# Moving the negated mean and part of the low split of a convolution input from VectorE to GpSimd in a four-layer graph kernel

**Profile.** How to read it: one execution, slowest core, us unless ns; L and a number is a source line. 1 busy time by engine, 2 the same in 40 slices (tenths; PEclk the granted TensorE clock), 3 DMA queues, 4 the chain that set the end, 5 groups by cost and what they waited for, 6 DMA issues and landing times.

```text
span 1056.9 us, 21365 instructions
## 1 busy us (share of the span) xinstructions
PE 1018.2 (96%) x7014; PEld 919.4 (87%) x7014; DVE 961.6 (91%) x3212; ACT 739.1 (70%) x1839; POOL 658.5 (62%) x970
## 2 busy tenths in 40 slices
PE   5999999999999999999999999999999999999975
PEld 4888898898999888899889899888889988989965
DVE  5768999999999999999999999999999999999887
ACT  4565777777767776777767777777677777677654
POOL 6755666656666666666666666666665665666452
PEclk9999999999999999999999999999999999999999
DMA  6100111100111110111110111111011111011000
GB/s 204 32 21 1 31 41 41 42 17 25 41 41 41 41 39 4 40 41 41 41 41 14 29 41 42 41 41 35 7 41 41 41 41 41 3 39 31 11 11 21
DMA packets 69293, 37.95 MB, mean 36 GB/s; under 512 B 2368, under 2 KB 68544, under 8 KB 69184
## 3 DMA queue, kind: packets, MB, share of 16 engines
q1 hardware_dynamic: 69184, 36.59, 12.0%
HBM read 28.19 MB, written 8.39 MB: 35 GB/s over the span
## 4 chain that ended last, share of the span: by engine, by line
PE 76%; DVE 14%; POOL 3%; ACT 3%; issue 3%; DMA 0%; SPq 0%; DVEq 0%; POOLq 0%; ACTq 0%
PE banks L1667 17%; PE banks L1669 15%; PE banks L1668 15%; PE banks L1679 8%; PE banks L1673 6%; PE banks L1843 3%; PE banks L1844 3%; PE banks L1845 3%; PE banks L1880 3%; PE banks L1879 3%; DVE SL L1153 2%; DVE Q L1226 2%; DVE banks L1228 2%; ACT banks L783 2%; DVE SL L1152 1%
## 5 line engine op out<-in xcount | busy, mean ns | idle before, releaser
L1667 PE MATMUL banks<-SH,WHI 128*128 128x256 f32 x576 | 178.3, 310 | 5.7 <-DVE SL L1153 5.7
L1668 PE MATMUL banks<-SL,WHI 128*128 128x256 f32 x576 | 164.6, 286 | 0.0
L1669 PE MATMUL banks<-SH,WLO 128*128 128x256 f32 x576 | 164.3, 285 | 0.0
L701 ACT ACTIVATE XH<-X,NR,RS 128x128 f32<-128x128 f32 x256 | 105.4, 483 | 24.3 <-POOL NR L492 24.2
L1667 PEld LDWEIGHTS banks<-SH,WHI 128*128 128x128 f32 x576 | 109.0, 189 | 11.2 <-issue 11.1
L1668 PEld LDWEIGHTS banks<-SL,WHI 128*128 128x128 f32 x576 | 109.3, 190 | 0.1
L1669 PEld LDWEIGHTS banks<-SH,WLO 128*128 128x128 f32 x576 | 108.9, 189 | 0.0
L488 POOL TENSOR_TENSOR VE<-MV,EPS 128x4 f32<-128x4 f32 (+1 forms) x98 | 19.9, 203 | 141.7 <-DVE NM L1115 141.7
L490 POOL TENSOR_TENSOR RS<-VE,MHALF 128x4 f32<-128x4 f32 (+1 forms) x98 | 98.8, 1008 | 7.7
L1107 DVE BATCH_NORM_STATS2 ST<-X 128x6 f32<-128x128 f32 x384 | 83.3, 279 | 1.2
L1668 PE MATMUL banks<-SL,SUMH 128*128 128x256 f32 x256 | 73.5, 287 | 0.0
(11 more groups left out here) (201 smaller groups left out, 3693.1 us busy)
## 6 DMA issues: line engine op xcount, KB each, us to landing
X<-in_x SPq DMA_DIRECT2D x32, 256.0 KB, 4.3
ADJ<-in_adj SPq DMA_DIRECT2D x32, 256.0 KB, 4.5
ADJT<-in_adjT SPq DMA_DIRECT2D x32, 256.0 KB, 3.0
out<-OUT SPq DMA_DIRECT2D x31, 256.0 KB, 3.4
X<-in_split_w SPq DMA_DIRECT2D x1, 512.0 KB, 6.2
WSTAGE<-in_split_w SPq DMA_DIRECT2D x1, 512.0 KB, 7.0
X3M<-in_split_w SPq DMA_DIRECT2D x1, 512.0 KB, 7.8
OUT<-in_split_w SPq DMA_DIRECT2D x1, 512.0 KB, 8.7
```

The source lines that it names most:

```text
L701: last = aa(dst[:, j], src[:, j], func, scale=scale[:, j:j + 1], bias=bias[:, j:j + 1])
L1667: mm(o, wh, hi, start=start, stop=False)
L1668: mm(o, wh, lo, start=False, stop=False)
L1669: return mm(o, wl, hi, start=False, stop=stop)
```

**Old kernel.**

| | before |
|---|---|
| median of three runs | 1058.49 us (1058.36 to 1060.69) |
| the profiled execution | 1058.73 us, span 1056.9 us |
| PE busy | 1018.2 us, 96% |
| DVE busy | 961.6 us, 91% |
| ACT busy | 739.1 us, 70% |
| POOL busy | 658.5 us, 62% |
| chain that ended last | PE 76%, DVE 14%, POOL 3%, ACT 3%, issue 3% |

**Computes.**

```python
h = jnp.maximum(_layernorm(x, axis=-1), 0.0)
x = x + _L0_gnn_ref(h, adj, ...)      # normalised adjacency times (h W)
h = jnp.maximum(_layernorm(x, axis=-1), 0.0)
x = x + _L1_gnn_ref(h, adj, ...)      # convolutions, Gaussian messages, GRU
h = jnp.maximum(_layernorm(x, axis=-1), 0.0)
x = x + _L2_gnn_ref(h, adj, ...)      # attention, left/self/right, a layer norm inside
h = jnp.maximum(_layernorm(x, axis=-1), 0.0)
x = x + _L3_gnn_ref(h, adj, ...)      # gated mix of two graph filters
...
# in layer 1
h = jax.nn.relu(_bn(_conv1d(xc, conv1_w, 0), ...))
h = _bn(_conv1d(h, conv2_w, 8), ...)           # 17 taps
x_conv = jnp.transpose(jax.nn.relu(h + xc), (0, 2, 1))
```

**Change tried.** Three things are edited. The negated mean is made by GpSimd from the finished mean, in one operation a layer norm instead of two on VectorE. The low parts of the two difference rows (576 of the 864 columns of SL) are made by GpSimd in a new operation `cdL`, for which TensorE's `cv0` waits by a semaphore of its own; VectorE keeps the odd row. And the order of the calls is a new one on TensorE, VectorE, ScalarE and GpSimd, in the head, the loop and the tail; the dummy matmuls `warm` in the head and the tail are changed in number too.

```diff
+            def negated_mean(k, g):
+                p = g.slot % 2
+                pp.tensor_scalar(NM[k][:, p, g.own], MV[k][:, p, g.own, 0], -1.0, None, ALU.mult)
...
             def rstd(k, g):
                 pp.tensor_tensor(VE[k][:, p, g.own], MV[k][:, p, g.own, 1], EPS[:, 0:4][:, g.own], ALU.add).then_inc(p_ve[k], 1)
+                negated_mean(k, g)
...
+            def cdL(g):
+                pool.wait_ge(a_c1H, g.n + 1)
+                pp.tensor_tensor(SL[:, 1:3], CD[:], SH[:, 1:3].bitcast(F32), ALU.subtract).then_inc(p_cdL, 1)
...
             def stats(k, g, src):
-                dve.wait_ge(v_st[k], g.n * 2 + 1)
-
-                vv.tensor_scalar(NM[k][:, p, g.own], ST[k][:, g.own, 1], -0.5, None, ALU.mult).then_inc(v_st[k], 1)
+                dve.wait_ge(v_st[k], g.n + 1)
                 for j in g.graphs:
-                    vv.bn_aggr(MV[k][:, p, j], ST[k][:, j])
-                dve.wait_ge(v_st[k], g.n * 2 + 2)
-                return vv.scalar_tensor_tensor(NM[k][:, p, g.own], ST[k][:, g.own, 4], -0.5, NM[k][:, p, g.own], ALU.mult,
-                                               ALU.add)
+                    last = vv.bn_aggr(MV[k][:, p, j], ST[k][:, j])
+                return last
...
             def c1L(g):
                 dve.wait_ge(a_c1H, g.n + 1)
-                vv.tensor_tensor(SL[:, 0], parity(C1, 1), SH[:, 0].bitcast(F32), ALU.subtract)
-                vv.tensor_tensor(SL[:, 1:3], CD[:], SH[:, 1:3].bitcast(F32), ALU.subtract).then_inc(v_c1L, 1)
+                vv.tensor_tensor(SL[:, 0], parity(C1, 1), SH[:, 0].bitcast(F32), ALU.subtract).then_inc(v_c1L, 1)
...
             def cv0(g):
                 pe.wait_ge(v_c1L, g.n + 1)
+                pe.wait_ge(p_cdL, g.n + 1)
                 conv2(g, 0)
```

More of the change, by code:

```diff
@@ L276, in build @@
         p_ve, p_pw, p_rs = [[sem(f"p_{s}{k}") for k in range(5)] for s in ("ve", "pw", "rs")]
-        (p_keep, p_sc0, p_adji, p_cd, p_xb, p_dl, p_di, p_hsd, p_d23, p_lnw, p_lnb) = [sem("p_" + s) for s in
-                   "keep sc0 adji cd xb dl di hsd d23 lnw lnb".split()]
+        (p_keep, p_adji, p_cd, p_xb, p_dl, p_di, p_hsd, p_d23, p_lnw, p_lnb, p_cdL) = [sem("p_" + s) for s in
+                   "keep adji cd xb dl di hsd d23 lnw lnb cdL".split()]
         def row_of(name):
@@ L588, in head @@
                 cd(nth(0))
+                cdL(nth(0))
                 pw0(nth(1))
                 adji(nth(1))
-                copy_lsr()
                 xb(nth(1))
                 rs1(nth(1))
+                adji(nth(2))
+                copy_lsr()
+                cd(nth(1))
+                cdL(nth(1))
+                pw0(nth(2))
+                rs2(nth(0))
                 xb(nth(2))
+                pw0(nth(3))
+                rs1(nth(2))
+                dl(nth(0))
+                di(nth(0))
                 shift_row()
[L596 to L605, removed]
                 hsd(nth(0))
                 cd(nth(2))
+                cdL(nth(2))
+                adji(nth(3))
                 rs4(nth(0))
+                xb(nth(3))
                 lnw(nth(0))
@@ L621, in one_step @@
                 cd(c)
+                cdL(c)
                 rs4(e)
@@ L625, in one_step @@
                 lnw(e)
+                lnb(e)
                 rs2(d)
-                lnb(e)
+                xb(b)
                 rs3(e)
-                xb(a)
+                rs1(b)
             def tail():
-                rs1(nth(29))
+                xb(nth(30))
                 di(nth(27))
@@ L868, in head @@
                 h1Te(nth(0))
+                sum_high(0)
                 c1(nth(0))
+                c1H(nth(0))
                 sum_high(1)
-                c1H(nth(0))
                 sTe(nth(0))
@@ L907, in head @@
                 c1H(nth(2))
+                q2(nth(1))
                 r(nth(1))
                 z(nth(1))
+                nn(nth(1))
+                hp(nth(3))
                 ch(nth(0))
-                nn(nth(1))
                 sTe(nth(2))
-                u0e(nth(3))
-                exp(nth(2))
                 msgr(nth(2))
                 mE(nth(2))
+                exp(nth(2))
+                u0e(nth(3))
                 xh2(nth(1))
+                h2H(nth(1))
                 nmH(nth(2))
-                h2H(nth(1))
                 xh3(nth(0))
@@ L960, in one_step @@
                 c1(b)
+                q2(c)
                 c1H(b)
@@ L994, in tail @@
                 z(nth(29))
+                nn(nth(29))
                 fh(nth(27))
-                nn(nth(29))
                 ch(nth(28))
+                sTe(nth(30))
+                hp(nth(31))
+                gate(nth(27))
+                mE(nth(30))
+                u0e(nth(31))
+                exp(nth(30))
+                xh2(nth(29))
                 msgr(nth(30))
-                sTe(nth(30))
-                gate(nth(27))
-                hp(nth(31))
+                h2H(nth(29))
                 ex(nth(27))
[L1003 to L1007, removed]
                 nmH(nth(30))
@@ L1012, in tail @@
                 xh1(nth(31))
+                xcH(nth(30))
                 h3H(nth(28))
+                h1H(nth(31))
                 h1Te(nth(31))
-                h1H(nth(31))
-                xcH(nth(30))
                 c1(nth(31))
+                q2(nth(30))
                 c1H(nth(31))
-                q2(nth(30))
                 r(nth(30))
                 g3e(nth(28))
+                nn(nth(30))
                 z(nth(30))
-                nn(nth(30))
-                msgr(nth(31))
                 fh(nth(28))
                 ch(nth(29))
+                gate(nth(28))
                 sTe(nth(31))
-                gate(nth(28))
+                msgr(nth(31))
+                xh2(nth(30))
                 exp(nth(31))
-                xh2(nth(30))
                 mE(nth(31))
+                h2H(nth(30))
                 ex(nth(28))
-                h2H(nth(30))
-                xh3(nth(29))
+                nmH(nth(31))
                 simA(nth(30))
                 simB(nth(30))
-                nmH(nth(31))
-                q2(nth(31))
+                xh3(nth(29))
                 xcH(nth(31))
                 h3H(nth(29))
+                q2(nth(31))
                 r_t(half(0))
@@ L1043, in tail @@
                 z(half(0))
-                g3e(nth(29))
                 nn_t(half(0))
                 z(half(1))
+                g3e(nth(29))
                 nn_t(half(1))
+                ch(nth(30))
                 fh(nth(29))
-                ch(nth(30))
                 gate(nth(29))
                 xh2(half(0))
+                xh2(half(1))
                 h2H(half(0))
+                h2H(half(1))
                 ex(nth(29))
-                xh2(half(1))
-                h2H(half(1))
+                xh3(nth(30))
                 simA(nth(31))
-                xh3(nth(30))
                 simB(nth(31))
                 h3H(nth(30))
+                g3e(nth(30))
+                fh(nth(30))
                 ch(half(0))
-                g3e(nth(30))
                 ch(half(1))
-                fh(nth(30))
+                gate(nth(30))
                 xh3(half(0))
-                gate(nth(30))
+                ex(nth(30))
                 h3H(half(0))
-                ex(nth(30))
                 xh3(half(1))
@@ L1396, in head @@
                 low_part(0)
-                tap_sum(0)
                 x1(nth(0))
                 bn1(nth(0))
-                bn0(nth(1))
                 deg(nth(1))
                 low_part(1)
+                tap_sum(0)
+                tap_sum(1)
                 low_part(2)
                 h1L(nth(0))
-                tap_sum(1)
                 low_part(3)
+                sum_low(0)
+                bn0(nth(1))
+                s(nth(0))
                 msgp(nth(0))
-                s(nth(0))
                 c1L(nth(0))
-                sum_low(0)
                 sum_low(1)
                 at(nth(0))
+                xm(nth(0))
+                x1(nth(1))
+                bn1(nth(1))
                 deg(nth(2))
                 bn0(nth(2))
-                x1(nth(1))
-                bn1(nth(1))
-                xm(nth(0))
                 nmL(nth(0))
+                dve.wait_ge(v_bn[0], 3)
                 bn0(nth(3))
                 xc(nth(0))
-                deg(nth(3))
                 h1L(nth(1))
@@ L1425, in head @@
                 s(nth(1))
+                ni(nth(0))
                 c1L(nth(1))
-                ni(nth(0))
+                deg(nth(3))
                 dh(nth(0))
@@ L1438, in head @@
                 deB(nth(0))
+                nmL(nth(1))
                 hleB(nth(0))
-                nmL(nth(1))
+                xc(nth(1))
+                h1L(nth(2))
                 diag(nth(0))
-                h1L(nth(2))
-                xc(nth(1))
                 xcL(nth(1))
@@ L1466, in head @@
                 deB(nth(1))
+                hleB(nth(1))
```

(202 more changed lines are left out.)

125 lines of the change are left out of this document (60 added, 65 removed).

**Effect.** Run time went down by 0.55%.

| | before | after |
|---|---|---|
| median | 1059.17 us (1058.02 to 1061.52, 7 runs) | 1053.76 us (1051.51 to 1055.25, 7 runs) |
| profiled execution | 1058.73 us, span 1056.9 us | 1053.41 us, span 1051.6 us |
| DVE busy | 961.6 us, 91% | 897.4 us, 85% |
| POOL busy | 658.5 us, 62% | 731.8 us, 70% |
| PE busy | 1018.2 us, 96% | 1018.0 us, 97% |

The ratio of after to before is 0.9945, with a 95% interval of 0.9931 to 0.9960: the change takes off 5.4 us.

The account below looks back on a forecast made before the run. TensorE was taken to bound the loop, busy 99.48 of 100 us. Half of at most 13 us in the loop, with 1 us won at the ends and perhaps 1 lost elsewhere, made 1058.5 - 6.5, or 1052 us, between 1043.5 and 1060.

Parts of the forecast that it names:

- the two ends: Head and tail: VectorE's latency counts more there, so the removed small operations and the reordering should give 1 us.
- What VectorE gives up pays only where TensorE waits for it: Loop: TensorE bounds it, so the about 87 us removed from VectorE are not a saving by themselves.
- The loop term: First convolution matmul of each group: wait of 5.7 us plus slow start of 7 us, at most 13, half counted.
- the move of the low part by itself: Start of each group's convolution: TensorE's 5.7 us wait for VectorE's low part shrinks; GpSimd has room, a third idle.
- strongest way to the other side: Loop: GpSimd stands for ScalarE's rounding, later scales come 2 us late, TensorE waits 0.2 us more a group; about 1065 us; slower 0.15.
- The new orders, reckoned at plus or minus 1 us: Reordering at the ends, with the removed small operations, gives 1 us; new orders elsewhere may take 1 us back.

**Why the prediction was right, and where it was off.**

**The direction and the time held, the time in part by luck.** The forecast was 1052 us, between 1043.5 and 1060; the kernel takes 1053.8, and 0.9945 (0.9931 to 0.9960) of the time before. Of its terms the loop was put too low (6 to 7 us won, 8.5 measured) and the two ends had the wrong sign (1 us won, 3.2 lost); the two errors partly cancel.

**The main cause.** The two moves together take TensorE's waits for VectorE out of the loop. With both moved to GpSimd and every order left as it was, the kernel takes 1051.8 us (0.9920), a step of the loop (one group of graphs, taken over the 26 steps from group 4 to group 30) 30.81 us instead of 31.30, and TensorE is busy 100.00 of 100 us in the middle of the run. With the new orders as well, a step takes 30.97 us and over 26 steps 8.5 us are won, of which the head, up to group 4, gives back 3.3.

**Why it takes both.** Neither move does it alone. With only the negated mean on GpSimd the kernel took 1056.3 us (0.9969): VectorE then waits 21.5 us instead of 10.4 for ScalarE's tanh ahead of the gate sums, and behind that tanh stand the gate sums, some small operations and the low part, as long as before, so TensorE waits 5.8 us for the low part as it did. With only the low part on GpSimd it took 1064.3 us (1.0043): TensorE's wait for the low part is all but gone from the loop, and 10.1 us with it, but TensorE loses as much at two other places, 6.1 us of it ahead of transposes that wait for one of VectorE's later results. VectorE's negated mean, left in place, grew: the first of its two operations from 35.0 to 66.7 us, which more than ate up the 24.0 us. These operations on four columns, of 0.17 us each, met GpSimd's long ones more often, and such a one ended only when GpSimd's had ended. In each step three short VectorE operations were held so, one in the kernel before; with the negated mean on GpSimd none was, in any of the four kernels that have it there. The negated mean off VectorE therefore removes 63 us of work and also the operations that the low part on GpSimd would hold up; the low part off VectorE cuts the stretch behind the tanh. The new orders show the same and more strongly: 1087.6 us with neither moved, 1105.8 with the low part alone, 1076.1 with the negated mean alone, 1053.8 with both.

**"What VectorE gives up pays only where TensorE waits for it": held.** The runs show it at its clearest with the negated mean moved alone: 63 us off VectorE gave 0.3% of the time.

**The loop term, 6 to 7 us of at most 13: right in kind, too small.** It rested on one wait, that for the low part (5.7 us), and on the slow matmul behind it (about 0.24 us a group), and counted on half of the two. With the moves alone the loop won 12.6 us, and 10.2 of them lie at that very place: from the last filter matmul ahead of the convolution to the convolution's second matmul it is 0.39 us less a group. So the ceiling was well sized for the moves, and halving it was the step that was off; its reason, that GpSimd's part must itself be in time, did not bear out, as GpSimd was in time in the loop. The other 2.4 us are about what the negated mean moved alone won (2.3 us). The new orders as the change has them gave back 4.1 of the 12.6 us, hence 8.5. There the convolution's first matmul stands behind 128x128 matmuls and still takes 0.36 us, where behind 128x256 ones it takes 0.28 with no wait ahead of it.

**That the move of the low part by itself takes that wait away and so wins: wrong as a step.** The prediction priced only GpSimd's own delay and not what GpSimd's longer work does to VectorE's small operations: moved alone, the low part cost about 4 us instead of winning. That the forecast of the whole held was luck in this step, as the other move took those operations away.

**The two ends, 1 us won: this term failed.** The head lost 3.3 us, and the end won 0.1. The prediction's strongest way to the other side was that GpSimd stands still for the rounding and hands out later scales late. It does stand, 0.8 us a group, but in the loop no wait of TensorE of any size shows for it. In the head it is felt: with both moves in the old orders the bias of the second group came 3.85 us later, and group 4 came 5.9 us later (142.19 us against 136.34). With the low part alone moved group 4 came at 142.11, with the negated mean alone at 136.50, so in the old orders the low part is what costs the head. The new orders have 3.3 of these 5.9 us.

**The new orders, reckoned at plus or minus 1 us: they are no gain of their own.** With the old work in the new orders the kernel takes 1087.6 us (1.0259), since TensorE waits 20.6 us for the low part. With the moved work they are not told apart from the old orders by the times (0.9945 and 0.9920, the intervals overlap). In the profiles they save 2.6 us of the head and cost 0.16 us in each step of the loop. Waits explain little of that (over the 26 steps TensorE is idle 0.6 us in them and 0.0 in the old orders), so its matmuls are spaced wider; which neighbours do it was not tried, but for the slow first matmul above.

**What to carry to other kernels.**

When an in-order engine feeds the busiest one, look at what stands between its last wait and the result that is needed: work taken away ahead of that wait only lengthens the wait, as with the 63 us here that alone gave 0.3%. When work goes to GpSimd, also look up which short VectorE operations fall into its time, for 24 us moved there cost VectorE 32 us in operations that take 0.17 us each when nothing holds them. Two moves that each come to nothing or less can belong together, so try them together before giving either up, and look at the first groups separately, where an operation put into the middle of an engine's list delays everything behind it.

**What the runs showed of the hardware.**

A VectorE operation on 128x4 float32 in SBUF can be held for as long as a GpSimd operation runs. With the new orders and the low part alone moved, one that takes 0.15 us took 1.28 us in every step of the loop; in the one shown it started 0.15 us into GpSimd's subtraction of 576 columns. With the low part alone moved in the old orders, two that take 0.17 us took 1.00 and 0.62. All three ended 0.02 to 0.03 us behind GpSimd's. The Trainium skill, in "SBUF — State Buffer", section "Who interferes with whom", says that a VectorE instruction with two SBUF inputs, or a tensor_scalar in a mode with two ports, and a GpSimd instruction that reads SBUF take a shared pair of ports by an exclusive lock, and that the later one waits for the whole of the other. The traces agree: these were a scalar_tensor_tensor with two SBUF inputs and a tensor_scalar, and both waited to the end of GpSimd's. Whether this tensor_scalar ran in a mode with two ports no trace shows.

The reverse shows too. With both moves in the old orders, GpSimd's small operations PW and NM, of 0.20 and 0.23 us elsewhere, took 0.65 and 0.67 us in the head, while VectorE made the low parts of the summed weights from two inputs in SBUF (start, length, engine, what; the first of the two stood behind GpSimd's SL, which ran from 29.43 to 31.10):

```profile
29.76 1.89 DVE L1118 TENSOR_TENSOR SUML<-DL,SUMH 128x512 fp32r<-128x512 f32 x1
31.57 0.68 DVE L1118 TENSOR_TENSOR SUML<-DR,SUMH 128x512 fp32r<-128x512 f32 x1
```

```profile
31.67 0.67 POOL L464 TENSOR_SCALAR NM<-MV 128x4 f32<-128x4 f32 x1
```

The first took 1.89 us and ended at 31.65, the second 0.68 us. NM, begun at 31.67 inside the second, ended at 32.34, 0.09 us behind it.

A wait of TensorE costs more than its idle time. Ahead of the convolution it was idle for 0.16 us in the group shown, but the second convolution matmul started 0.40 us earlier against the last filter matmul once the wait was gone (0.63 to 0.23 us): without it the matmuls start 0.11 to 0.12 us apart, each of them 0.28 us long in the trace, while the matmul ahead of the wait runs out by itself and the one behind it takes 0.36 us. The trace's ends of matmuls are modelled; the 0.40 us is read from starts alone.
